# Residual graph layer with layernorm: one joined store of the main rows, turning back at once, one direct transfer

## The diff under test

The per-group stores leave ScalarE's loop. In their place the queue of the loads (SP) stores the rows of all six main groups in one transfer, issued behind the mid group's loads and ahead of the last group's. TensorE turns the mid group back directly after its contraction, before any of the last group. Only the last transfer of the last group (two slots) is direct now, instead of the last three (six slots), and the multiplication of the last group's aggregate by W_agg comes behind the direct matmuls instead of before the last of them.

```diff
--- before.py
+++ after.py
@@ -13,10 +13,10 @@
 RING = 4
 MID_TAIL = ((4, 4), (2, 2, 2, 2))
 LAST_LOADS = (8, 12, 12, 10, 7, 5, 4, 2, 2, 2)
-DIRECT_LOADS = 3
...
@@ -41,7 +41,7 @@
     CHUNK = COLS // BANKS
     PER_BANK = MAIN_SLOTS // BANKS
     WHOLE = C - len(MID_TAIL)
-    DIRECT_J0 = T - sum(LAST_LOADS[-DIRECT_LOADS:])
+    DIRECT_J0 = T - LAST_LOADS[-1]
     PAIRS = (T - DIRECT_J0) // 2
     assert C * SUB == T == sum(LAST_LOADS) and LAST_T0 + LAST_SLOTS == T and C % RING == 0
     assert DIRECT_J0 % 2 == 0 and all(sum(pieces) == SUB for pieces in MID_TAIL) and MID_SLOTS == MAIN_SLOTS
@@ -142,6 +142,8 @@
                                      adj_mid[c, :, s:s + n].rearrange("q s n -> q (s n)")
                                      ).then_inc(mid_tail_loaded[c - WHOLE][k], 16)
                         s += n
+            sp.wait_ge(out_ready, G)
+            sp.dma_start(out_rows[:, 0:MID_T0], res[:, 0:MID_T0]).then_inc(stored, 16)
 
             sp.wait_ge(slot_free, LAST * C - RING + 1)
             j = 0
@@ -216,7 +218,8 @@
                 last.then_inc(slot_free, 1)
 
             j = 0
-            for k, n in enumerate(LAST_LOADS[:-DIRECT_LOADS]):
+            turn_back(MID)
+            for k, n in enumerate(LAST_LOADS[:-1]):
                 pe.wait_ge(last_loaded[k], 16)
                 for s in range(n):
                     h = (j + s) % 2
@@ -224,23 +227,15 @@
                                             ring[:, 0, (j + s) * P:(j + s + 1) * P],
                                             start=j + s < 2, stop=j + s >= DIRECT_J0 - 2)
                 j += n
-                if k == 0:
-
-                    turn_back(MID)
             last.then_inc(last_done, 1)
             pe.wait_ge(xw_copied, 1)
-            for k, n in enumerate(LAST_LOADS[-DIRECT_LOADS:]):
-                pe.wait_ge(last_loaded[len(LAST_LOADS) - DIRECT_LOADS + k], 16)
-                if k == DIRECT_LOADS - 1:
-
-                    pe.wait_ge(agg_copied, LAST * BANKS + 1)
-                    nc.tensor.matmul(last_rows, aggT[:, 0:P], wagg2[:], start=False, stop=False)
-                for s in range(n):
-                    last = nc.tensor.matmul(last_rows, ring[:, 0, (j + s) * P:(j + s + 1) * P],
-                                            xw[:, (j + s - DIRECT_J0) // 2, (j + s) % 2],
-                                            start=j + s == DIRECT_J0, stop=j + s == T - 1)
-                j += n
-            last.then_inc(rows_done, 1)
+            pe.wait_ge(last_loaded[len(LAST_LOADS) - 1], 16)
+            for j in range(DIRECT_J0, T):
+                nc.tensor.matmul(last_rows, ring[:, 0, j * P:(j + 1) * P], xw[:, (j - DIRECT_J0) // 2, (j - DIRECT_J0) % 2],
+                                 start=j == DIRECT_J0, stop=False)
+
+            pe.wait_ge(agg_copied, LAST * BANKS + 1)
+            nc.tensor.matmul(last_rows, aggT[:, 0:P], wagg2[:], start=False, stop=True).then_inc(rows_done, 1)
 
         @block.scalar
         def _(act):
@@ -264,16 +259,16 @@
 
             with act.Fori(0, G) as g:
                 group(g)
+
                 act.wait_ge(out_ready, g + 1)
-                rows = bass.ds(g * MAIN_SLOTS, MAIN_SLOTS)
-                act.dma_start(out_rows[:, rows], res[:, rows]).then_inc(stored, 16)
             group(MID)
             act.wait_ge(last_done, 1)
             nc.scalar.copy(aggT[:, 0:P], last_acc[:, 0:P]).then_inc(agg_copied, 1)
             std_of(std_last[:], mv[:, 1:2], 1.0, LAST_STEP0 + LAST_VAR_STEP)
             act.wait_ge(out_ready, LAST + 1)
             act.dma_start(out_rows[:, LAST_T0:T], res[:, LAST_T0:T]).then_inc(stored, 16)
-            act.wait_ge(stored, 16 * (LAST + 1))
+
+            act.wait_ge(stored, 3 * 16)
 
         @block.vector
         def _(dve):
```

## What the kernel has to compute

```python
agg = A_hat @ (X @ W_agg)
aggregated_term = w[:, None] * jax.nn.relu(agg)
residual_term = (1.0 - w)[:, None] * X
x = _layernorm(x + (aggregated_term + residual_term), axis=-1)
```

## The kernel as it stood

| | |
|---|---|
| Time, median of 3 (lowest to highest) | 645.03 us (644.7 to 645.36) |
| Time of the profiled execution | 645.26 us |
| Its span | 643.1 us |
| TensorE matmul busy | 512.7 us (80%) |
| VectorE / ScalarE busy | 47.4 us (7%) / 13.2 us (2%) |
| Mean granted TensorE clock | 0.933 of full |
| Moved | 272.82 MB, mean 424 GB/s |
| Chain that ended last | DMA 75%, PE 24% |

### Its profile

One profiled execution on the slowest core, in us unless ns is written; L12 is line 12 of the kernel. 1 busy time (PEld: TensorE's weight loads), 2 busy tenths in 40 slices (PEclk: granted clock), 3 DMA queues, 4 the chain that ended last, 5 costly groups with the idle time before them and its releaser, 6 DMA issues.

```text
span 643.1 us, 6495 instructions
## 1 busy us (share of the span) xinstructions
PE 512.7 (80%) x2959; PEld 225.0 (35%) x2959; DVE 47.4 (7%) x80; ACT 13.2 (2%) x32; POOL 0.7 (0%) x7
## 2 busy tenths in 40 slices
PE   1778989878797888797887879787977878786897
PEld 1233334323233333343332344232423333332346
DVE  2000002000003000021000030000300000300004
ACT  1000000000000000000000000000000000000001
POOL 0000000000000000000000000000000000000000
PEclk9979879898999978989889988889989889999899
DMA  9999999999999999999999999999999999999995
GB/s 364 433 437 438 430 418 436 425 439 438 438 429 422 444 417 438 438 436 426 438 429 422 438 438 424 438 438 429 422 443 420 438 438 436 418 445 427 418 416 208
DMA packets 11687, 272.82 MB, mean 424 GB/s; under 512 B 1696, under 2 KB 2080, under 8 KB 3872
## 3 DMA queue, kind: packets, MB, share of 16 engines
q1 hardware_dynamic: 10512, 270.86, 98.1%
q10 hardware_dynamic: 1168, 1.84, 0.8%
HBM read 270.60 MB, written 2.10 MB: 424 GB/s over the span
## 4 chain that ended last, share of the span: by engine, by line
DMA 75%; PE 24%; issue 0%; SPq 0%; DVE 0%; ACT 0%; DVEq 0%
DMA ring<-adj_main_dram 64%; PE bank L186 22%; DMA ring<-adj_mid_dram 11%; PE bank L223 1%; PE bank L197 0%; PE bank L239 0%; SPq L132 0%; SPq L128 0%; SPq L123 0%; SPq L122 0%; DVE res L329 0%; ACT std_last L257 0%; DVE y_last L323 0%; DVE stats L325 0%; DVE y_last L324 0%
## 5 line engine op out<-in xcount | busy, mean ns | idle before, releaser
L186 PE MATMUL bank<-ring,x_sb 128*64 128x384 f32 x2688 | 486.7, 523 | 113.2 <-DMA ring<-adj_main_dram 99.3
L186 PEld LDWEIGHTS bank<-ring,x_sb 128*64 128x64 f32 x2688 | 200.5, 147 | 395.7 <-issue 250.1
L314 DVE SCALAR_TENSOR_TENSOR y<-bank,w_sb 128x192 f32<-128x192 f32 x21 | 7.5, 358 | 574.8 <-PE bank L197 574.8
L262 ACT COPY aggT<-bank 128x384 f32<-128x384 f32 x21 | 8.7, 487 | 572.4 <-PE bank L186 572.4
L197 PE MATMUL bank<-wagg,aggT 128*128 128x64 f32 x126 | 15.6, 278 | 3.5 <-ACT aggT L262 3.5
L197 PEld LDWEIGHTS bank<-wagg,aggT 128*128 128x128 f32 x126 | 14.6, 192 | 7.7 <-ACT aggT L262 7.5
L170 PE MATMUL bank<-ident,x_sb 128*128 128x128 f32 x3 | 0.9, 429 | 9.1 <-DMA x_sb<-x_dram 9.1
L223 PE MATMUL bank<-ring,x_sb 128*64 128x128 f32 x116 | 6.7, 273 | 0.0
L223 PEld LDWEIGHTS bank<-ring,x_sb 128*64 128x64 f32 x116 | 6.4, 137 | 0.4 <-issue 0.4
L299 DVE TENSOR_TENSOR y<-y,res 128x576 f32<-128x576 f32 x7 | 5.3, 758 | 1.0
L307 DVE TENSOR_TENSOR res<-y,rstd 128x576 f32 x7 | 5.3, 759 | 0.2
(11 more groups left out here) (22 smaller groups left out, 7.7 us busy)
## 6 DMA issues: line engine op xcount, KB each, us to landing
ring<-adj_main_dram SPq DMA_DIRECT2D x48, 4608.0 KB, 35.5
ring<-adj_mid_dram SPq DMA_DIRECT2D x6, 4608.0 KB, 35.3
ring<-adj_mid_dram SPq DMA_DIRECT2D x2, 2304.0 KB, 32.8
ring<-adj_mid_dram SPq DMA_DIRECT2D x4, 1152.0 KB, 31.1
x_sb<-x_dram SPq DMA_DIRECT2D x1, 2048.0 KB, 8.2
out_dram<-res ACTq DMA_DIRECT2D x6, 288.0 KB, 15.6
ring<-adj_last_dram SPq DMA_DIRECT2D x2, 768.0 KB, 28.5
ring<-adj_last_dram SPq DMA_DIRECT2D x1, 640.0 KB, 30.4
```

Of the source, the lines that this page charges most:

```text
L186: last = nc.tensor.matmul(acc[h * D:(h + 1) * D, b, 0:CHUNK], x_sb[:, j], ring[:, slot, at:at + CHUNK], start=j < 2, stop=j >= T - 2)
L262: nc.scalar.copy(aggT[:, b * CHUNK:(b + 1) * CHUNK], acc[:, b, 0:CHUNK]).then_inc(agg_copied, 1)
L314: last = nc.vector.scalar_tensor_tensor(out=y[:, b * PER_BANK:(b + 1) * PER_BANK], in0=rows_ps[:, b].rearrange("p (n d) -> p n d", d=D), s ...
```

## Forecast, written ahead of the run

The prediction took TensorE's backlog to bound the kernel's end, and the data's arrival after the change. It summed 645.03 - 2.0 (TensorE's earlier end) - 0.4 (bigger packets) = 642.6 us, range 641.4 to 644.6.

## On the chip

New time over old: 0.9976, so close to no change.

The median went from 644.88 to 643.38 us (14 executions each); the ratio is 0.9976, 95% interval 0.9969 to 0.9984: faster by 0.24%, 1.5 us. The profiled execution of after took 643.17 us, its span is 641.1 us.

The account below looks back on a forecast made before the run.

Parts of the forecast that it names:

- The end is TensorE's backlog behind the transfers: In the last 40 us, TensorE ends at 639.19 us, 3.2 us after its last data lands at 636.0.
- The store takes some 4.2 us, and brings the groups before it forward by as much: 1.77 MB of stores, moved between the last two groups' loads, take 4.2 us; earlier groups' data arrives up to 4.2 earlier.
- A burst of writes might run at half the rate: Rival at the moved stores: pure writes at half rate add 4.2 us to the transfers' end, 647.2 us; slower 0.12.
- Turning back at once shows a wait of 0.8 us and takes 2.2: On TensorE after the mid group's contraction: the wait for the copy shows, some 0.8 us, and turning back takes 2.2.
- After the last landing stand 0.2 + 0.8 + 0.2 us: TensorE's end after 636.0 us: four matmuls 0.2, copy and handovers 0.8, two more matmuls 0.2, ending at 637.2.
- The bigger packets save 0.4 us: Main rows' stores: second queue takes 5.1 us where the first queue's rate would ask 4.3; 0.4 us counted as saved.
- the sum: TensorE's end: last landing 636.0 + 1.2 = 637.2 us, 2.0 us before 639.2.

## Review

### Why the prediction was right, and where it was off

**Measured outcome and its main cause.** The kernel went from 644.88 to 643.38 us, ratio 0.9976 (0.9969 to 0.9984). The main cause is the pair of joined store and turning back at once: the two together, with the three direct transfers kept, gave 0.9984 (0.9975 to 0.9993), some 1.0 of the 1.5 us. The rest goes with the single direct transfer; the trace bears that out, but the times alone do not, as the intervals overlap. Neither half of the pair gains by itself: the store alone made the kernel slower, 1.0039 (1.0027 to 1.0051), and the new order of TensorE's work (with the single direct transfer) without the store changed nothing that can be measured, 0.9999 (0.9990 to 1.0007). The store's 1.77 MB, moved behind the mid group's loads, bring the mid group's data up to 4.2 us sooner (its last piece is there at 621.8 us, with the stores in the loop at 626.0), while the last landing stays at 636.1. So TensorE's work of the mid group moves out of the end, and its last matmul came at 637.11 instead of 639.18 us.

**"The end is TensorE's backlog behind the transfers": right, partly for another reason.** Before, the last data landed at 636.0 and TensorE ended 3.2 us later. But part of the backlog in the profiled execution of before was a spell of lower clock: from 605 to 610 us the granted clock was 0.71, and the contraction of three loads took 25.14 us instead of 3 x 7.99 = 23.97. Such spells come and go: in the same trace some loads took 7.99 us and others 9.68. That one stood just ahead of the end in this trace was chance, and the prediction read it as backlog. With the stores in the loop, the new order and no such spell behind 603.87 us, TensorE waited for the mid group's last piece and still finished 2.6 us behind the last landing (638.77 against 636.2).

**"The store takes some 4.2 us, and brings the groups before it forward by as much": right.** With the store left out of the kernel after, the last landing moved from 636.1 to 632.1, 4.0 us, and the mid group's last piece came 4.2 us sooner than with the stores in the loop.

**"A burst of writes might run at half the rate": it does not.** 1.77 MB in 4.0 to 4.2 us is 420 to 440 GB/s, about the rate of the reads around it (409 to 435 GB/s from 600 to 620 us).

**"Turning back at once shows a wait of 0.8 us and takes 2.2": right in size, 0.67 and 2.19 us, but its worth was not seen.** The prediction counted it as a small cost. It is what makes the store pay, and it does so through the clock. Left behind the first load of the last group, the turning back waits with it: TensorE stood idle for 3.29 us, the granted clock then fell to 0.50 until about 636 us, and 118 matmuls behind the first load (the turning back's 18 and 100 of the last group) took 11.0 us instead of 7.8. That is how the kernel with the joined store alone came to 647.43 us. Filler matmuls in the idle stretch kept the clock at 1.00 and the same 118 took 7.8 us; the filler was longer than the idle stretch, so that kernel still took 646.39 us. With turning back at once the waits are 0.67, 0.38 and 0.78 us and the clock stays at 1.00. By the Trainium skill, "TensorE: Matmul & The Clock Gate", section "What's actually happening", the share of clock pulses that pass is set by how busy the array has recently been; the idle wait before the fall, and its absence with filler, agree.

**"After the last landing stand 0.2 + 0.8 + 0.2 us": near, 1.0 us instead of 1.2.** The four direct matmuls took 0.59 us, not 0.2, but the copy runs beside them. The last 60 accumulating matmuls took 62 ns each, 3.74 us, instead of the 56 of the estimate, since weight loads among them still waited for data (0.9 us from 630 to 638 us), and ended at 636.28, only 0.2 us after the last landing. With three direct transfers kept, TensorE ended at 637.81 instead of 637.11; 0.2 of these 0.70 us are a later last landing in that trace, so the single direct transfer is worth some 0.5 us. A direct matmul took 129 ns, an accumulating one about 63, and the tail behind the last accumulating matmul shrank from 1.72 to 0.83 us.

**"The bigger packets save 0.4 us": wrong, this is one step that failed.** The second queue's busy share suggested 0.8 us too much for its bytes, and half was counted. The last landing was at 636.0 us in the kernel before, at 636.2 with the same stores and the new order, and at 636.1 with the joined store: nothing saved. The busy share of a queue whose packets mix with another's was not time that its removal gives back. The Trainium skill, "DMA: Bandwidth & Descriptors", section "Issuing engines are not separate DMA queues", says that transfers from any engine run on the same 16 engines and interleave; the landings agree: with the rows on either queue they stand within 0.2 us of each other. Split into six transfers on the queue of the loads the same rows did cost more: the last landing came at 636.9 us and the kernel took 644.21.

**The rest of the miss is the profile of before itself.** TensorE's end moved by 2.07 us, as the sum said (2.0), yet the medians differ by 1.5. The profiled execution of before took 645.26 us, 0.38 above its median, and that of after 643.17, 0.21 below: 2.09 - 0.38 - 0.21 = 1.50. So of the forecast gain of 2.4 us, 0.4 were packets that saved nothing, and 0.5 to 0.6 the distance of two single traces from their medians; the spell of lower clock in the trace of before is a likely part of that distance, not a measured one. The forecast 642.6 us was 0.8 below the measured time, inside its range of 641.4 to 644.6.

**What stays open.** Why six stores on the queue of the loads end 0.8 us later, by packet size, by the number of transfers or by the later issue of the loads, was not told apart, nor how much of their time is the clock. How the gain divides between the pair and the single direct transfer rests on single traces, as the intervals of the times overlap. A filler of the right length was not tried; what the store alone would take at full clock, about 647.4 - 3.3 = 644.1 us, is worked out and not measured. That is close to the 643.91 with turning back at once, which would mean that the order is worth the clock and little else.

### What to carry to other kernels

Before data is made to arrive earlier, follow each engine's queue past the point: work that has its inputs must not stand behind a wait for data that has not landed, or the earlier arrival turns into idle time and, on TensorE, into a lower clock for what follows. Transfers that nobody waits for belong behind the loads of work that must still be computed; here one transfer did better there than six. And a gain of a few tenths of a per cent read from one trace should be checked against how far that trace lies from the median.

### What the runs showed of the hardware

- One idle stretch of 3.29 us on TensorE was followed by 3.3 us more for the same work: with the granted clock at 0.50 until about 636 us, 100 small matmuls took 7.78 us instead of 5.61. Shorter waits came before such a fall as well: with six stores, TensorE's waits of 0.58, 0.67, 1.25 and 0.76 us were followed by a granted clock of 0.50 from 630 to 633 us; with one store and the new order, waits of 0.59, 0.67, 0.38 and 0.78 us were not.
- The main rows' 1.77 MB cost the same transfer time as 864 packets mixed in from a second queue over 440 us and as one joined transfer of 144 packets in the queue of the loads: the last landing was at 636.0 to 636.2 us and at 636.1, without these rows at 632.1. As a block of six transfers in the queue of the loads they cost 0.8 us more.
- A float32 matmul statement here is two instructions. Of 384 columns they took 0.17 us each where the statements write two halves of the PSUM partitions in turn (48 in 7.99 us), and 0.32 us each in a row of 18 that all write the same half; the cause of the difference was not tested.
